# Masked softmax of a graph layer: product, cap and row maxima as one instruction of four graphs each, in place of two of two graphs

## The diff under test

Product, cap and maxima are issued once over all four graphs, and every semaphore that counted the halves counts once per group: `s_z_raw`, `s_z` and `s_nmax`. The order of the stages on all engines stays.

```diff
             def load_adj(S, i):
                 g = i * (SLOTS * GROUP) + S.n * GROUP
-                after(sp, S.s_z_raw, 2 * i)
+                after(sp, S.s_z_raw, i)
...
             def load_cap(S, i):
                 g = i * (SLOTS * GROUP) + S.n * GROUP
-                after(sp, S.s_z, 2 * i)
+                after(sp, S.s_z, i)
...
             def exps(S, i):
-                act.wait_ge(S.s_nmax, 2 * (i + 1))
+                act.wait_ge(S.s_nmax, i + 1)
...
-            def times_adj(S, i, k):
-                if k == 0:
-                    dve.wait_ge(S.s_sim_ps, i + 1)
-                    dve.wait_ge(S.s_adj_in, 16 * (i + 1))
-                two = slice(HALF * k, HALF * k + HALF)
-                dve.tensor_tensor(S.C[:, two, :], S.C[:, two, :], S.ADJ[:, two, :], ALU.mult)\
+            def times_adj(S, i):
+                dve.wait_ge(S.s_sim_ps, i + 1)
+                dve.wait_ge(S.s_adj_in, 16 * (i + 1))
+                dve.tensor_tensor(S.C[:, :, :], S.C[:, :, :], S.ADJ[:, :, :], ALU.mult)\
                     .then_inc(S.s_z_raw, 1)
 
-            def capped(S, i, k):
-                dve.wait_ge(S.s_z_raw, 2 * i + k + 1)
+            def capped(S, i):
+                dve.wait_ge(S.s_z_raw, i + 1)
                 dve.wait_ge(S.s_cap_in, 16 * (i + 1))
-                two = slice(HALF * k, HALF * k + HALF)
-                dve.tensor_tensor(S.Z[:, two, :], S.C[:, two, :], S.CAP[:, two, :], ALU.min)\
+                dve.tensor_tensor(S.Z[:, :, :], S.C[:, :, :], S.CAP[:, :, :], ALU.min)\
                     .then_inc(S.s_z, 1)
 
-            def maxima(S, i, k):
-                dve.wait_ge(S.s_z, 2 * i + k + 1)
-                two = slice(HALF * k, HALF * k + HALF)
-                dve.tensor_reduce(S.NMAX[:, two], S.Z[:, two, :], X_AXIS, ALU.max, negate=True)\
+            def maxima(S, i):
+                dve.wait_ge(S.s_z, i + 1)
+                dve.tensor_reduce(S.NMAX[:, :], S.Z[:, :, :], X_AXIS, ALU.max, negate=True)\
                     .then_inc(S.s_nmax, 1)
...
-                at(times_adj, second, n - 3, 0)
-                at(times_adj, second, n - 3, 1)
-                at(capped, second, n - 3, 0)
-                at(capped, second, n - 3, 1)
-                at(maxima, second, n - 3, 0)
-                at(maxima, second, n - 3, 1)
+                at(times_adj, second, n - 3)
+                at(capped, second, n - 3)
+                at(maxima, second, n - 3)
...
```

More of the change, by code:

```diff
@@ L1235, in one_round @@
                 at(new, first, n - 3, 0)
[L1236 to L1241, removed]
+                at(times_adj, first, n - 2)
+                at(capped, first, n - 2)
+                at(maxima, first, n - 2)
                 at(weights_high, first, n - 2)
```

## What the kernel has to compute

```python
def _L0_gnn_ref(matrix, mask, adj, W):
    intermediate = jnp.einsum('bsh,hd->bsd', matrix, W)
    similarities = jnp.einsum('bsd,btd->bst', intermediate, matrix)
    similarities = similarities * adj
    key_mask = mask[:, None, :].astype(bool)
    masked = jnp.where(key_mask, similarities, NEG_INF)
    attn = jax.nn.softmax(masked, axis=-1)
    output = jnp.einsum('bst,bth->bsh', attn, matrix)
    return output
...
h = jnp.maximum(_layernorm(x), 0.0)
x = x + _L0_gnn_ref(h, nodemask, adj, L0_gnn_W)
x = x + _L1_gnn_ref(relu(norm(x)), adj, ...)   # 8 heads, tanh(scores * adj)
x = x + _L2_gnn_ref(relu(norm(x)), adj, ...)   # 5 steps of a gated recurrent unit
x = x + _L3_gnn_ref(relu(norm(x)), adj, ...)   # one graph convolution
```

## Baseline

| what | before |
|---|---|
| median of 3 runs | 1517.36 us (1516.36 to 1519.41) |
| the profiled execution: time, span | 1516.5 us, 1514.3 us |
| mean granted clock of TensorE | 0.985 |
| PE (TensorE matmuls) | 1450.0 us busy, 96% |
| DVE (VectorE) | 1235.8 us busy, 82%, 2930 instructions |
| ACT (ScalarE) | 1142.6 us busy, 75% |
| POOL (GpSimd) | 647.4 us busy, 43% |
| product L1031, cap L1038, maxima L1044 | x64 each; 428, 416 and 412 ns each |

### Profiler output for the unedited kernel

The page is one execution under the profiler, slowest core; times in us unless marked ns, Lnnn a source line. Parts: engine busy times, 40 slices in busy tenths (PEclk is TensorE's granted clock), DMA queues, the critical chain, the costliest instruction groups (busy, mean ns, idle before and its releaser), DMA issues.

```text
span 1514.3 us, 30138 instructions
## 1 busy us (share of the span) xinstructions
PE 1450.0 (96%) x10506; PEld 1159.4 (77%) x10506; DVE 1235.8 (82%) x2930; ACT 1142.6 (75%) x2142; POOL 647.4 (43%) x873
## 2 busy tenths in 40 slices
PE   4789999999999999999999999999999999999995
PEld 2567888878887878877778778878878888788774
DVE  4688888888888888888888888888888888888753
ACT  2587888788778778778778777878877887887652
POOL 1134435444434545434554434444444344544442
PEclk8799999999999999999999999999999999999997
DMA  3000001100000010000000100000010001000000
GB/s 97 21 22 22 22 15 29 29 22 22 28 29 14 21 35 21 21 14 28 27 21 21 35 21 14 28 28 21 21 35 22 15 29 29 22 8 15 9 7 14
DMA packets 57095, 36.07 MB, mean 24 GB/s; under 512 B 2368, under 2 KB 52672, under 8 KB 57024
## 3 DMA queue, kind: packets, MB, share of 16 engines
q1 hardware_dynamic: 55728, 33.76, 7.6%
q10 hardware_dynamic: 1296, 1.38, 0.3%
HBM read 26.68 MB, written 8.45 MB: 23 GB/s over the span
## 4 chain that ended last, share of the span: by engine, by line
PE 88%; DVE 7%; ACT 2%; issue 2%; POOL 0%; DMA 0%; DVEq 0%; ACTq 0%; POOLq 0%
PE P L362 9%; PE P L485 9%; PE P L490 8%; PE P L491 7%; PE P L439 6%; PE P L451 4%; PE P L505 3%; PE P L502 3%; PE P L521 2%; PE P L520 2%; PE P L522 2%; PE P L519 2%; PE P L512 2%; PE P L498 2%; PE P L503 2%; PE P L381 2%
## 5 line engine op out<-in xcount | busy, mean ns | idle before, releaser
L916 POOL TENSOR_TENSOR ZH<-ZG,HT 128x512 f32<-128x512 f32 x160 | 205.5, 1285 | 488.9 <-ACT ZG L764 488.8
L911 POOL TENSOR_TENSOR HTL<-HT,HTH 128x512 fp32r<-128x512 f32 x160 | 205.3, 1287 | 222.6 <-DVE HTH L1150 191.6
L490 PE MATMUL P<-HTH,WHHH 128*128 128x512 f32 x480 | 219.2, 457 | 0.2
L491 PE MATMUL P<-HTH,WHHL 128*128 128x512 f32 x480 | 190.0, 396 | 0.0
L1098 DVE TENSOR_TENSOR SC<-P,ADJT 128x1024 f32<-128x1024 f32 x128 | 156.1, 1219 | 27.2 <-PE P L439 26.8
L764 ACT ACTIVATE ZG<-P,BRZ 128x512 f32<-128x512 f32 x160 | 109.7, 686 | 70.4 <-PE P L522 68.5
L745 ACT ACTIVATE SC<-SC 128x1024 f32<-128x1024 f32 x128 | 136.1, 1063 | 32.0 <-DVE SC L1098 30.7
L706 ACT ACTIVATE HA<-XA,SHIFT,RSTD 128x128 f32<-128x128 f32 x256 | 110.4, 488 | 50.7 <-POOL SHIFT L905 50.7
L759 ACT ACTIVATE R<-P,BRZ 128x512 f32<-128x512 f32 x160 | 109.1, 695 | 50.0 <-PE P L505 48.9
L1131 DVE SCALAR_TENSOR_TENSOR P<-P,SMALL,R 128x512 f32<-128x512 f32 x160 | 119.2, 754 | 33.0 <-ACT R L759 31.7
L485 PEld LDWEIGHTS P<-A,H 128*128 128x128 f32 x1024 | 129.0, 192 | 21.0 <-ACT H L775 12.6
(11 more groups left out here) (122 smaller groups left out, 3808.4 us busy)
## 6 DMA issues: line engine op xcount, KB each, us to landing
XIN<-in_x SPq DMA_DIRECT2D x32, 256.0 KB, 3.1
ADJ<-in_adj SPq DMA_DIRECT2D x32, 256.0 KB, 3.0
CAP<-cap_dram SPq DMA_DIRECT2D x32, 256.0 KB, 3.3
out<-OUT SPq DMA_DIRECT2D x32, 256.0 KB, 2.5
ZH<-in_w2t ACTq DMA_DIRECT2D x1, 256.0 KB, 5.8
B1R<-in_b1r ACTq DMA_DIRECT2D x1, 256.0 KB, 6.5
SQUARE<-in_square ACTq DMA_DIRECT2D x1, 192.0 KB, 4.1
R<-in_wiht ACTq DMA_DIRECT2D x1, 192.0 KB, 4.8
```

The costliest lines, as they stand in the source:

```text
L490: pe.matmul(bank[:, :, :], WHHH[:, c, :], S.HTH[:, :, :], start=True, stop=False)
L491: pe.matmul(bank[:, :, :], WHHL[:, c, :], S.HTH[:, :, :], start=False, stop=False)
L911: pool.tensor_tensor(S.HTL[:, :, :], S.HT[:, :, :], S.HTH[:, :, :].bitcast(F32), ALU.subtract).then_inc(S.s_htl, 1)
L916: pool.tensor_tensor(S.ZH[:, :, :], S.ZG[:, :, :], S.HT[:, :, :], ALU.mult)\
```

## Measured

Run time went up by 1.7%.

The kernel became slower: 1544.59 us as the median of five runs (1541.34 to 1547.08) against 1519.41 us before (five runs, 1516.36 to 1520.16). The ratio is 1.0171 with a 95% interval of 1.0161 to 1.0182, or 25.2 us.

The account below looks back on a forecast made before the run. TensorE, 96% busy, was taken to bound the kernel. VectorE's +0.07 us per slot and round made 2.2 us if all on the path, counted as about 0.2 us; forecast 1517.4 us, range 1514.4 to 1520.4 us.

Parts of the forecast that it names:

- TensorE bounds the kernel, and a loss needs a new wait on it: TensorE, 96% busy and 88% of the chain: VectorE changes count only through a new TensorE wait or shortening its 3.2 us.
- The durations of the changed instructions: VectorE's product, cap and maxima: 2.06 us of queue against 1.99, maxima ready after 2.15 us against 2.08.
- What of that is on the path: VectorE's softmax: +0.07 us per slot and round, 2.2 us if all on the path; under a tenth counted, about 0.2 us.
- a change within 0.2%: Whole kernel's time staying within 0.2% of before: chance 0.76, against 0.13 for faster and 0.11 for slower.
- Fewer instructions buy nothing on an engine that is not the limit: VectorE, six instructions turned into three, 32 times: no gain from the lower count, since the chain hardly passes through VectorE (7%).
- The prediction's own way to a slower kernel: Later exponentials push ScalarE's next gate behind TensorE's need, 0.15 us in each of 32 places: 1522 us; slower had chance 0.11.

## Looking back

### Why the prediction was wrong

**The main cause.** The kernel is 25 us slower because of where VectorE's loop now begins in its list of instructions, and not because of the softmax. With 28 instructions fewer ahead of the loop, VectorE fetches loop code again in every round: 69 instruction packets in the run in place of 29, and it stands still at each jump back, for 2.81 us in the round at 766 us. With 28 idle semaphore increments put ahead of the loop, and the softmax still in whole instructions, the kernel took 1521.83 us against 1520.63 for the kernel before, and the pause and the extra packets were gone. The other way round, the untouched kernel before with 107 such increments took 1546.57 us against 1519.93 (two runs).

**TensorE bounds the kernel, and a loss needs a new wait on it: right.** The new wait is 2.36 us in the round at 766 us, for the copy of the intermediate product (`OT`), which VectorE makes right behind the pause. TensorE's waits for it sum to 17.3 us in seven rounds.

**The durations of the changed instructions: right.** The prediction had 2.06 us of VectorE's queue for product, cap and maxima, and the maxima ready after 2.15 us; the trace has 2.06 and 2.14.

**What of that is on the path: the right kind, too small.** The softmax itself was forecast to cost about 0.2 us in the run. In the changed kernel with 28 increments ahead of its loop, the head features `XN` come at 510.78 and, six rounds on, at 1047.92 us, so a round takes 89.52 us; in the kernel before they come at 596.22 and, two rounds on, at 775.13 us, 89.46 us a round. That is 0.06 us a round, an estimated 1 us over 16 rounds. It agrees with the ratios of the changed kernel with 28 increments, 1.001 (1.0001 to 1.002), and with 16, 1.0007 (0.9996 to 1.0019), which hold the cost of the increments too. On this effect alone the forecast of a change within 0.2% would have held.

**"Fewer instructions buy nothing on an engine that is not the limit": this step failed.** It took the instructions for work alone, and put everything else that their number does at nothing. They are also code that has to lie somewhere, and their number ahead of the loop decides where the loop lies: that was the measured 25.2 us. The prediction's own way to a slower kernel, a gate of ScalarE that comes too late for TensorE in 32 places, for 1522 us, was not it either: from 450 to 1200 us TensorE waited for nothing but VectorE's copy `OT` (17.3 us) and `XN` (3.2 us, as before).

**The sum of the loss.** The changed kernel with only 8 increments ahead of its loop kept the loss. There `XN` comes at 516.24 and six rounds on at 1069.32 us: 92.18 us a round against 89.46, or 2.72 us more. Eight jumps back make 21.8 us, of a measured 1543.07 - 1520.63 = 22.4 us. The changed kernel as it is takes 2.7 to 3.0 us more in four of six rounds (609.69 to 702.04 us is 92.35 us), and in two of six about 4.3 us more. In those two the granted clock of TensorE fell after the pause. The windows of the changed kernel (from and to, length, busy us of PE, PEld, DVE, ACT and POOL, granted clock, DMA share, GB/s):

```profile
858.00:880.00 22.00, 19.87 (x168) 16.10 (x169) 17.48 (x35) 14.09 (x26) 6.41 (x8) 0.92 0.00 1
880.00:900.00 20.00, 19.59 (x119) 15.83 (x117) 16.64 (x41) 17.55 (x35) 11.40 (x18) 1.00 0.15 39
```

The mean of 0.92 means a part of the stretch at 1.2 GHz and the rest at 2.4 GHz, worked out as 22 x 0.08 x 2 = 3.5 us at the lower level. At half speed that costs about 1.7 us, near the 4.3 - 2.8 = 1.5 us that such a round took beyond the others. TensorE had waited for VectorE's copy just before. The kernel before has 1.00 in all its windows from 500 to 1037 us. In the other four rounds the same pause left the clock alone, and the length of the wait does not tell them apart: 2.66 and 2.44 us where the clock fell, 2.34 to 2.63 us where it did not. So the fall is a consequence that comes now and then. The profiled execution is 30.6 us longer than that of before, more than the medians' 25.2; most of the surplus lies ahead of 517 us (`XN` at 517.26 against 506.71 us, 10.55 us for a single jump back until then), and single runs differ there.

The Trainium skill, in "Runtime: NRT & Kernel Launch", section "Instruction fetch mechanics", says that a taken branch whose target is not in the two blocks that the engine holds has to wait until the block is fetched. The traces agree that such a wait exists: every kernel with the pause has the packets, and none without it. The same section gives the store of most engines as 32 KiB, filled in blocks of 16 KiB, or 256 instructions. On the block the measurement differs, and decides: the packets are 8.3 KB, about half of that, which at 256 instructions in 16 KiB is an estimated 130 instructions. The places of the loop agree. A loop of 280 instructions was slow from instruction 699 on (1542.65 us, ratio 1.0154) and slow again 128 instructions further on, from 827 (1546.57 us, ratio 1.0184), but the same loop was fast from 720 on, and the changed loop of 272 was slow from 700 and fast from 708. In blocks of 256, one of them beginning between 700 and 708 as the other places ask, the loop from 827 on would have lain in two blocks like the fast ones.

What stays open: why a loop that reaches into a fourth block of 128 is fetched again at all. Five packets a round would fit four blocks of the loop and the next one behind it, fetched ahead and pushing the first one out; no run looked at that by itself. The size of 128 is inferred, and the place where a block begins is known only to lie from 701 to 707 of VectorE's list as built.

### What to carry to other kernels

When a change alters the number of instructions in or ahead of a loop, count each engine's list and look, in the trace, for "issue" idle time at the first instruction of a round and for instruction packets in the steady state. If they are there, pad the list ahead of the loop by some idle increments before the change is judged: here 16 of them gave a ratio of 1.0007, where 8 had given 1.0161. The loss came once per jump back, and here it reached the end of the run because TensorE, which bounds the kernel, waits for one of the first results behind the jump.

### What the runs showed of the hardware

- A loop of 272 to 280 VectorE instructions ran with no instruction packet at all from 500 to 1100 us when it began at 708 or 720, and with 31 when it began at 692, 699, 700 or 827. Each jump back then paused VectorE for 2.8 to 2.9 us on average, at once (2.81 us in one round) or in two parts (1.99 and 0.78 us in one round).
- Semaphore increments at the start of the list cost little: with 28 of them and the loop placed well the kernel was 1.2 us from the kernel before.
- Waits of TensorE of 2.66 and 2.44 us were each followed by a stretch at the lower granted clock, and four waits of 2.34 to 2.63 us in the same run left it at 1.00.
- An instruction on VectorE that reads the result of the one just before it started 0.73 us after it for 0.70 us of work; an independent successor of the same shape started 0.60 us after it.
